# Two cross-attention and MoE layers: the second layer's scores in two half-sets per tile, and the last MoE's first eight expert pairs issued among the attention's last steps

**Profile.** The page is one execution under the profiler, slowest core; times in us unless marked ns, Lnnn a source line. Parts: engine busy times, 40 slices in busy tenths (PEclk is TensorE's granted clock), DMA queues, the critical chain, the costliest instruction groups (busy, mean ns, idle before and its releaser), DMA issues.

```text
span 581.0 us, 17324 instructions
## 1 busy us (share of the span) xinstructions
PE 492.7 (85%) x6026; PEld 367.0 (63%) x6026; DVE 376.0 (65%) x1148; ACT 320.8 (55%) x778; POOL 273.0 (47%) x325
## 2 busy tenths in 40 slices
PE   2899998999889539999986879998998888687887
PEld 1566776777667328999973556766776666454444
DVE  6569789897667523444433888889988647423355
ACT  3454655567536416666645447666675635645554
POOL 2534344553634724777775425443432209332455
PEclk9999999999979758999995799999999875579999
DMA  6118423321012112454445022010000000000112
GB/s 184 47 50 189 118 75 102 106 79 29 20 47 64 58 46 33 65 66 61 63 44 170 2 62 77 13 30 21 11 2 3 2 2 1 2 0 1 38 43 69
DMA packets 50356, 30.39 MB, mean 52 GB/s; under 512 B 12128, under 2 KB 46688, under 8 KB 50272
## 3 DMA queue, kind: packets, MB, share of 16 engines
q1 hardware_dynamic: 32224, 17.23, 11.1%
q0 software_dynamic: 6640, 4.67, 6.0%
q10 hardware_dynamic: 11408, 7.38, 4.7%
HBM read 19.41 MB, written 9.85 MB: 50 GB/s over the span
## 4 chain that ended last, share of the span: by engine, by line
PE 64%; DVE 13%; issue 10%; ACT 7%; DMA 2%; POOL 2%; ACTq 1%; SPq 1%; DVEq 0%; POOLq 0%
PE f_H_ps L1022 8%; PE T_ps L802 8%; PE A_ps L815 7%; PE f_Y_ps L1031 6%; PE S_ps L791 6%; DVE maxes L551 4%; PE m_H_ps L1231 3%; PE Q_ps L708 3%; PE Q_ps L772 3%; PE S_ps L785 3%; PE Q_ps L697 2%; PE m_X_ps L1268 2%; PE m_X_ps L1215 2%; PE m_X_ps L1256 2%; PE X_ps L831 2%
## 5 line engine op out<-in xcount | busy, mean ns | idle before, releaser
L551 DVE TENSOR_REDUCE maxes<-S_ps 128x8 f32<-128x512 f32 x128 | 87.6, 684 | 49.2 <-PE S_ps L791 48.9
L385 POOL TENSOR_TENSOR k_blk<-kT,col_a 128x512 f32<-128x512 f32 x64 | 67.6, 1068 | 100.5 <-ACT kT L446 65.7
L488 ACT ACTIVATE probT<-T_ps 128x512 f32<-128x512 f32 x128 | 76.1, 595 | 48.2 <-PE T_ps L802 44.1
L802 PE MATMUL T_ps<-col_a,prob 128*128 128x128 f32 x512 | 84.6, 289 | 8.7 <-ACT probT L488 4.9
L559 DVE TENSOR_TENSOR prob<-S_ps,maxes 128x512 f32<-128x512 f32 x128 | 88.5, 691 | 4.4
L802 PEld LDWEIGHTS T_ps<-col_a,prob 128*128 128x128 f32 x512 | 58.2, 145 | 47.2 <-issue 37.6
L983 POOL DMA_INDIRECT x_mid<-f_out,f_rows x39 | 60.6, 1553 | 37.9 <-DVE f_out L956 37.0
L815 PEld LDWEIGHTS A_ps<-v_blk,probT 128*64 128x64 f32 x2048 | 65.7, 139 | 10.8 <-issue 10.7
L815 PE MATMUL A_ps<-v_blk,probT 128*64 128x18 f32 x2048 | 72.1, 213 | 0.0
L947 DVE TENSOR_TENSOR f_hid<-f_H_ps,f_b 128x512 f32<-128x512 f32 x39 | 27.0, 692 | 50.2 <-PE f_Y_ps L1031 39.3
L791 PE MATMUL S_ps<-k_blk,qT 32*64 32x256 f32 x1024 | 46.9, 423 | 5.5 <-DVE prob L559 4.7
(11 more groups left out here) (176 smaller groups left out, 916.7 us busy)
## 6 DMA issues: line engine op xcount, KB each, us to landing
f_w<-in_W ACTq DMA_DIRECT2D x16, 256.0 KB, 3.0
ctxT<-in_ctxT SPq DMA_DIRECT2D x12, 256.0 KB, 3.2
f_rows<-sorted_rows SPq DMA_DIRECT2D x39, 64.5 KB, 2.0
out<-m_final SPq DMA_DIRECT2D x32, 64.0 KB, 1.5
x_all<-in_x SPq DMA_DIRECT2D x6, 256.0 KB, 5.3
x_mid<-x_all SPq DMA_DIRECT2D x6, 256.0 KB
x_all<-x_mid SPq DMA_DIRECT2D x6, 256.0 KB, 3.6
ctxT<-in_ctxT SPq DMA_DIRECT2D x8, 128.0 KB, 2.4
```

Source lines behind the costliest of these rows:

```text
L385: nc.gpsimd.tensor_tensor(k_blk[:, t % 2, :, :, :], kT[:, g.at(R), t - g.first, :].rearrange("p (b k) -> p b k", b=2).unsqueeze(2).to_broa ...
L488: nc.scalar.activation(probT[:, t % 2, 4 * h:4 * h + 4, :], T_ps[:, :, :], ACT.Exp, scale=SCALE).then_inc(probT_ready, 1)
L551: nc.vector.tensor_reduce(maxes[:, t % 2, h, :, :], half_of(h), X, ALU.max).then_inc(max_ready, 1)
L802: last = nc.tensor.transpose(T_ps[:, j, :], pair, ident[:, :])
```

**Old kernel.**

| | before |
|---|---|
| median of three runs | 583.38 us (580.41 to 584.18) |
| profiled execution, its own time | 583.38 us, span 581.0 us |
| TensorE matmul busy | 492.7 us (85%) |
| VectorE busy | 376.0 us (65%) |
| ScalarE busy | 320.8 us (55%) |
| GpSimd busy | 273.0 us (47%) |

**Task.**

```python
x = x + tanh(g_xattn[0]) * L0_xattn(layernorm(x), ctx, ctx, mask)   # 16 heads of 8
x = x + tanh(g_ffn[0])   * L0_ffn(layernorm(x))                      # top-1 of 8 experts
x = x + tanh(g_xattn[1]) * L1_xattn(layernorm(x), ctx, ctx)          # 16 heads of 8, no mask
x = x + tanh(g_ffn[1])   * L1_ffn(layernorm(x))                      # top-2 of 16 experts

# L1_ffn: per sequence, capacity 8 slots in each expert
gate_probs = softmax(x @ w_router)                 # 16 logits
top_k_probs, indices = top_k(gate_probs, 2)
buf[expert, slot] = x                              # slot by rank, dropped past capacity
o = (silu(buf @ w_gate) * (buf @ w_fc)) @ w_proj   # hidden 64
y = sum_k top_k_probs[k] * o[indices[k], slot[k]]
```

**Patch.**

1. In the second layer a tile's scores are issued as two sets of four products, one for each PSUM buffer; a set waits only for the reader of its own buffer, and the first set stands one iteration earlier. VectorE waits for each set by itself.
2. The routing steps of the second layer's last groups get earlier iteration numbers.
3. The first eight expert pairs of the last MoE, and all 32 moves, are steps of the second attention's lists: 16 moves four to an iteration in iterations 63 to 66, then a pair and two moves in each of iterations 67 to 74. The rings of one-hot matrices get eight places for four, and PSUM buffers are assigned anew.
4. The router's softmax of the last three groups is made by one subtraction, one exponential and one sum for all their tiles, where each tile had an exponential of its own.

```diff
+MOVES_AT = 2 * NT - 1
+EXPERTS_AT = MOVES_AT + NT // 8
+RAISE_AT = EXPERTS_AT + 5
+SINGLY = 7
+ONE_BY_ONE = GROUPS[SINGLY].first
+ALL_RAISED = ONE_BY_ONE + SINGLY + 2
...
+            steps = [(exp(1), tiles, shift(0)), (keep_logits, groups, settled(6, 9, short)), (avT_out, groups, tail(2)), (q_out, groups, head(-2 if masked else -3)),
+                     (keep_ranks, groups, settled(7 if masked else 8, 12, short)), (v_out, late_units, unit_head(-1)), (k_out, late, head(-3 if masked else -4)),
+                     (exp(0), tiles, shift(-1)), (r_xnT_out, groups, settled(5, 8, short)), (xnT_out, groups, head(-4)), (normed, tiles, shift(-8)), (r_normed, units, lambda u: settled(4, 7, short)(u.group))]
             if not masked:
-                steps += [(raise_, groups, lambda g: g.last + 12 if g.last + 12 < 2 * NT else 2 * NT + 13)]
-            run(steps + hook["scalar"](act))
+                steps += [(raise_, groups[:SINGLY], tail(12)), (raise_last, [None], lambda _: RAISE_AT)]
+            run(hook["first_scalar"](act) + steps + hook["scalar"](act))
...
-                    dve.wait_ge(scored, t + 1)
+                    dve.wait_ge(scored, 2 * t + h + 1)
...
+            def lower_last(_):
+                at = slice(ONE_BY_ONE, NT)
+                dve.wait_ge(top_ready, NT)
+                nc.vector.tensor_tensor(raised_last[:, :, :], r["logits"][:, at, :],
+                                        r["top"][:, at, 0:1].to_broadcast([P, NT - ONE_BY_ONE, E1]), ALU.subtract).then_inc(lowered, 1)
+
+            def sum_last(_):
+                dve.wait_ge(raised_done, ALL_RAISED)
+                nc.vector.tensor_reduce(r["total"][:, ONE_BY_ONE:NT], raised_last[:, :, :], X, ALU.add).then_inc(summed, 1)
...
-            steps = [(norm_shift, groups, head(-9)), (r_norm_shift, groups, settled(4, 7) if masked else tail(6)), (maximum(0), tiles, shift(-1)), (subtract(0), tiles, shift(-1)), (maximum(1), tiles, shift(-1)), (subtract(1), tiles, shift(-1)),
-                     (divide, units, unit_end(1)), (add, groups, tail(3)), (r_stat, units, lambda u: u.group.last + 4 + (u.k if u.group.own <= LAST_GROUPS else 0) if masked else unit_tail(4)(u)), (stat, units, unit_head(-12))]
+            steps = [(norm_shift, groups, head(-9)), (r_norm_shift, groups, settled(4, 7, short)), (maximum(0), tiles, shift(-1)), (subtract(0), tiles, shift(-1)), (maximum(1), tiles, shift(-1)), (subtract(1), tiles, shift(-1)),
+                     (divide, units, unit_end(1)), (add, groups, tail(3)), (r_stat, units, lambda u: u.group.last + 4 + (u.k if u.group.own < short or lag(u.group) > 1 else 0)), (stat, units, unit_head(-12))]
             if masked:
-                steps += [(choose, groups, settled(6, 11)), (rows, groups, settled(7, 12)), (mask, groups, head(-4))]
+                steps += [(choose, groups, settled(6, 11, short)), (rows, groups, settled(7, 12, short)), (mask, groups, head(-4))]
             else:
-                steps += [(slots, groups, tail(13)), (top, units, lambda u: u.group.last + 9 + u.k), (assign, groups, tail(11))]
+                steps += [(slots, groups, settled(9, 13, short)),
+                          (top, units, lambda u: u.group.last + 9 + u.k if u.group.own < short else settled(6, 9, short)(u.group)),
+                          (assign, groups, settled(7, 11, short)),
+                          (lower_last, [None], lambda _: RAISE_AT - 1), (sum_last, [None], lambda _: RAISE_AT + 1)]
             run(steps + hook["vector"](dve))
...
                 nc.tensor.matmul(Q_ps[:, 0:g.n, :], w["wq"][:, :], xnT[:, 0:g.n, :], start=True, stop=True).then_inc(q_made, 1)
 
+            def score_half(h):
+                def step(t):
+                    g = GROUP_OF[t]
+                    u = t - g.first
+                    pe.wait_ge(qT_ready, g.i + 1)
+                    pe.wait_ge(kblk_ready, t + 1)
+                    wait(pe, shifted, 2 * t - 1 + h)
+                    for b in range(2):
+                        for q in (2 * h, 2 * h + 1):
+                            rows = slice(q * 32, (q + 1) * 32)
+                            last = nc.tensor.matmul(S_ps[h][b * S:(b + 1) * S, q % 2, 0:HQ * S], qT[rows, g.at(R), u, b * S:(b + 1) * S],
+                                                    k_blk[rows, t % 2, b, :, :], start=True, stop=True,
+                                                    skip_group_check=True, tile_position=(q * 32, b * S))
+                    last.then_inc(scored, 1)
+                return step
+
...
                 last.then_inc(y_made, 1)
 
-            score_ahead = (score, tiles, shift(-1))
-            steps = [score_ahead, (turn_probs(1), tiles, shift(0)), (attend, tiles, shift(1)), (logit, groups[:7], settled(6, 9) if masked else tail(9)),
-                     (turn_av, groups, tail(2)), (project_q, groups, head(-2)), (output, groups, tail(3)),
-                     (logit, groups[7:], settled(6, 9) if masked else tail(9)),
-                     (rank if masked else rank_slots, groups, settled(7, 12) if masked else tail(12)), (project_v, late_units, unit_head(-1)), (project_k, late, head(-3)),
-                     (turn_probs(0), tiles, shift(-1)), (turn_r, groups, settled(5, 8) if masked else tail(8)), (turn_x, groups, head(-4))]
-            run(steps + hook["tensor"](pe))
+            score_ahead = (score if masked else score_half(1), tiles, shift(-1))
+            steps = [score_ahead, (turn_probs(1), tiles, shift(0)), (attend, tiles, shift(1)), (logit, groups[:7], settled(6, 9, short)),
+                     (turn_av, groups, tail(2)), (project_q, groups, head(-2 if masked else -3)), (output, groups, tail(3)),
+                     (logit, groups[7:], settled(6, 9, short)),
+                     (rank if masked else rank_slots, groups, settled(7 if masked else 8, 12, short)), (project_v, late_units, unit_head(-1)), (project_k, late, head(-3 if masked else -4)),
+                     (turn_probs(0), tiles, shift(-1)), (score_half(0), [] if masked else tiles, shift(-2)), (turn_r, groups, settled(5, 8, short)), (turn_x, groups, head(-4))]
+            run(hook["first_tensor"](pe) + steps + hook["tensor"](pe))
...
+    RING = 8
...
+    silu = space.take("m1_silu", [P, 2, N])
+    hid = space.take("m1_hid", [P, 2, N])
+    outT = [space.take("m1_outT0", [P, NB, E1, CAP]), late.take("m1_outT1", [P, NB, E1, CAP])]
     prob = late.take("m1_prob", [P, NT])
-    silu = late.take("m1_silu", [P, 2, N])
-    hid = late.take("m1_hid", [P, 2, N])
-    outT = late.take("m1_outT", [P, B, E1, CAP])
...
-    O_ps = [ps(f"O_ps{n}", [P, 512]) for n in range(2)]
-    T_ps = [X_ps[0][:, n, 0:3 * P] for n in range(2)]
-    Y_ps = [X_ps[1][:, n, 0:D] for n in range(2)]
+    T_ps = [ps(f"T_ps{n}", [P, 3 * P]) for n in range(2)]
+    O_ps = [X_ps[1][:, n, 0:N] for n in range(2)]
+    Y_ps = [X_ps[0][:, n, 0:D] for n in range(2)]
...
-    def stages(move, experts, back):
-        for c in range(PARTS):
-            for q in range(PAIRS):
-                if c + 1 < PARTS:
-                    for t in range(TURNS):
-                        move((c + 1) * K + q * TURNS + t)
-                experts(c * PAIRS + q)
-                if c > 0:
-                    for t in range(TURNS):
-                        back((c - 1) * K + q * TURNS + t)
-        for t in range(K):
-            back((PARTS - 1) * K + t)
+    def buffer(t):
+        return t % 2 if t < K else 0
+
+    def second_half(experts, back):
+        for q in range(PAIRS):
+            experts(PAIRS + q)
+            for t in range(TURNS):
+                back(q * TURNS + t)
+        for t in range(K, NT):
+            back(t)
...
     def move_tensor(eng):
         def move(t):
             if t < 2:
                 eng.wait_ge(done["shifted"], 4 * NT)
-                eng.wait_ge(done["probT_ready"], 4 * NT)
             eng.wait_ge(done["r_xn_ready"], NT + t + 1)
             eng.wait_ge(matrix, t + 1)
-            wait(eng, moved_out, t - 1)
+            wait(eng, moved_out, t - 1 if t < K else t)
...
             if n == 0:
                 eng.wait_ge(weights_in, 16 * 3)
-                eng.wait_ge(done["slots_known"], NG)
+                eng.wait_ge(done["probT_ready"], 4 * NT)
+                eng.wait_ge(done["divided"], units_to(2 * NG - 1))
...
+                eng.wait_ge(done["slots_known"], NG)
...
+        half = NT // 2
+
+        def move_at(t):
+            return MOVES_AT + t // 4 if t < half else EXPERTS_AT + (t - half) // 2
+
+        def matrix_at(t):
+            return MOVES_AT - 7 + t if t < 8 else move_at(t) - 1
+
+        def expert_at(n):
+            return EXPERTS_AT + n
+
+        sooner = [t for t in range(NT) if (t % 4 < 2 if t < half else t % 2 == 0)]
+        later = [t for t in range(NT) if t not in sooner]
+        pairs = range(E1 // 2)
 
         hooks[1].update(
+            first_scalar=lambda act: [(moves[1](act), sooner, move_at)],
```

(111 more changed lines are left out.)

19 lines of the change are left out of this document (7 added, 12 removed).

**After the run.** New time over old: 1.018, so slower.

The changed kernel takes 593.52 us (median of 12 runs), the kernel before 582.98 us (12 runs): a ratio of 1.018 (95% interval 1.014 to 1.022). The stretch that was to become shorter, the drain (from the attention's last output product to the first back), did so; the second layer's attention became longer by more.

A forecast was written before the change was run, and what follows sets the result against it. TensorE and VectorE were taken as nearly full in the attention, then routing chain before expert pairs as the path. About 13.5 us there, 3 for split scores and 1 for joint softmax: 17.5 off 583.4, or 566 us, between 554 and 577.

The forecast's parts named there:

- The step that failed: Second layer's attention: split scores act on VectorE's wait for scores; 3 us counted, as TensorE does the same products in order.
- 7 us for the layer: Second layer's attention: VectorE's wait for scores, 4.8 us in 80 us, taken as about 7 us over some 120 us.
- The step that held: Between the attention's last output product and the second half's first products: pairs run beside the routing chain, 18.5 of 52.7 us won.
- its 34.2 us: Stretch behind the attention: eight iterations of two moves, one up and one down product set, 4.28 us each at half clock.
- The term that was too small: Before the pairs: 16 first moves, 9.8 us at the half clock, charged 5 us because TensorE and VectorE idle there.
- The 1 us booked for the joint softmax: Stretch behind the attention: the joint softmax takes small pieces out of it, put at 1 us.
- The strongest counter-case: Stretch behind the attention: in-order lists make pairs and routing chain wait for each other, 66 us for 52.7, time 596; slower 0.04.

**Why the prediction was wrong.**

**The main cause.** Splitting a tile's eight score products into two sets of four took TensorE's overlap away. Eight products in eight places of the array run side by side and take 0.69 us; four in four places take 0.66 us, and a second set that starts after the first has ended adds its whole time. In 15 of the layer's 32 tiles transposes stand between the two sets. Score products rose from 20.45 to 33.55 us over the second layer's attention, with the same number of instructions, on the engine that was busy for 90% of it (129.8 of 144.7 us). That attention became 24.7 us longer, and the drain, the stretch behind it in which the last groups are routed, gave back only 17.4. The experiment that shows the cause moved the first set so that the second follows at once, and left all else of the change: 585.1 us, 0.996 of the kernel before, where the change has 593.5 and 1.018. With the scores issued whole again, and the projections of queries and keys and the key blocks back at their old iterations, the kernel took 580.3 us (0.991). Put on the kernel before by itself, with the earlier projections and key blocks that it asks for and the router's norm an iteration later, the split made it 1.035 of its time (606.5 us).

**The step that failed: the split was booked as a gain of 3 us.** The prediction said that VectorE waits for scores and that TensorE "must still do the same products in order", and so counted a part of that wait as won. The products are the same; their time is not, because it had been the time of products running side by side, and the sum put the loss of that at nothing. The row that shows it was there: a tile's 16 score records have a mean of 423 ns and take 0.69 us together. TensorE's wait for VectorE's probabilities, whose making frees the score buffers and which the split was to loosen, did fall, from 5.3 to 1.1 us over the attention. But VectorE's wait for the scores, from which the gain was to come, went from 15.7 to 31.8 us, so the bound lay with TensorE (waits in us, times, longest; three rows before, two after):

```profile
PE S_ps L791 <- DVE prob L559: 4.4, 8, 0.8
PE T_ps L802 <- DVE prob L559: 0.9, 2, 0.6
DVE maxes L551 <- PE S_ps L791: 15.7, 20, 3.8
PE T_ps L847 <- DVE prob L576: 1.1, 2, 0.6
DVE maxes L568 <- PE S_ps L814: 31.8, 20, 4.8
```

The prediction also took that wait too small: 4.8 us in 80 us of attention became 7 us for the layer, where the trace before has 15.7.

**The clock made the loss larger, and why it fell is open.** In eleven tiles at full clock the change costs 3.2 us, 0.29 us a tile, which makes some 9 us over the layer (an estimate from these tiles). Most of the rest goes with the clock, for which the prediction had no term in the attention: there TensorE is at 1.2 GHz for 33.9 us where before it was for 3.8, and at that clock a transpose set of 0.66 us takes 1.11. The 30.1 us more would cost some 15 us if TensorE were busy throughout (an estimate). Of the 30.1 us 6.6 lie at the attention's start, where the clock had not yet come back from its fall between the two layers; the split alone with the later norm had it back before its attention began.

In the change and in the split alone with the later norm the clock then falls at the same tile, at 403.8 and 401.1 us, for 13.7 us in both. But it isn't shown that separate sets cause this fall. The clock stays at 1.00 at that tile in the kernel with whole scores and the projections at their old iterations; with whole scores and the earlier projections, in a run of 590.1 us, it fell there too (0.62 from 404 to 408 us), behind the same two waits of TensorE (0.45 and 0.62 us; in the change 0.47 and 0.62). So the earlier projections, which the split asks for, may be what lets it fall; no run has separate sets without them. Nor do they always do so: with the sets adjacent, in a run of 591.9 us, it fell just behind that tile (0.53 from 408 to 412 us), and with the split alone and the router's norm at its old iteration it stayed at 1.00 there. The earlier projections also make TensorE wait 4.7 us in the attention for ScalarE's copies of the values, where before it waited 0.9. What in the activity decides isn't settled: TensorE was busy for 2.91 of the 4 us before the fall (400 to 404), and the kernel before was busy for 2.81 of the 4 us from 392 to 396 and kept its clock. The Trainium skill, "TensorE: Matmul & The Clock Gate", section "A second HAM failure mode: psum-queue depth-cycling", tells of a kernel whose clock swung because TensorE idled briefly and often between groups of products. The trace agrees as far as no long pause stands before the fall; it does not show why this stretch falls and the other does not.

**The step that held: the drain, its size in part by luck.** The prediction took 18.5 us off the stretch between the attention and the second half, because pairs and moves run beside the routing chain. Measured from the last output product to the first back it went from 52.5 to 35.1 us, 17.4 us, and with whole scores to 33.9, 18.6 us. The fear that pairs and chain would add up in the in-order lists (66 us) did not come true. But the stretch of the prediction began one output product too early (478.25 us; the last ended at 481.2), and its 34.2 us were eight iterations that fill TensorE at the half clock. In the trace the mean clock of the 35.1 us is 0.80 and TensorE is busy for 29.4 of them; the products were cheaper than booked, and steps of the routing chain stood on the path instead (before two of the moves TensorE waits 1.2 and 2.3 us for ScalarE).

**The term that was too small: the first moves.** Putting 16 moves and the earlier routing into the attention's last iterations was charged with 5 us. With whole scores the attention took 8.5 us longer than before, all of it in tiles 24 to 31, and the outputs behind it 1.7 us, so about 10 us. A part was a wait of one engine's list for another's: VectorE stood 4.1 us at one-hot matrices that GpSimd had not begun, TensorE then idled 2.0 us, and the clock fell for 6.9 us (3.4 before). With VectorE's part one iteration later the kernel took 575.2 us, the fastest of this study, and those tiles 38.5 us for 42.7. The 1 us booked for the joint softmax was not measured by itself.

**The strongest counter-case was sought in the wrong place.** It was looked for in the drain, whose mechanism was sound. The part with the small booked gain carried the large loss, because TensorE was the full engine there and the price of a split set on it was never read.

**Alone and within the change.** The split costs 3.5% alone (2.6 to 4.5) and, by the two ratios 1.018 and 0.991, some 2.7% within the change; each has an uncertainty of half a per cent or more, so they don't contradict each other. The traces agree up to tile 24: from tile 0 to there the attention took 18.6 us longer than before with the split alone and the later norm, and 19.7 with the whole change. Tile 0 of the second layer stands 2.4 to 5.5 us later in every changed kernel whose stretches are told here, partly before any changed instruction; this stays open.

**What to carry to other kernels.**

Before cutting a group of small products in two, read how long the whole group takes beside one of its products: if the group takes little more, the pieces will each take nearly as long as the whole, unless they follow one another directly. When work goes into another stage's in-order lists, set the consumer's step an iteration behind the producer's, since one early step blocks all that stands behind it on that engine. And cost an added microsecond on a full TensorE at both clocks: here the estimate is 9 us for the products at full clock and up to 15 us for the time at 1.2 GHz, though what let the clock fall was not found.

**What the runs showed of the hardware.**

- Score products of 32 rows by 64 columns: eight in eight places 0.69 us, four in four places 0.66 us (0.59 us from one start to the next instruction's), and two adjacent sets of four 0.69 us. At 1.2 GHz a set of four took 1.13 us.
- The granted clock fell at the same tile in three different programs: the change (403.8 us) and the split alone with the later norm (401.1 us), for 13.7 us in both, and whole scores with the earlier projections (0.62 from 404 to 408 us). Each time TensorE had waited about 0.46 and 0.62 us just before. In the three programs with the projections at their old iterations the clock was 1.00 there, one trace of each.
- Over the attention the three programs with separate sets were at 1.2 GHz for 32.5 to 34.4 us; the kernel before was for 3.8 us, and the two with whole scores and the old projections for 10.2 and 3.4 us (one trace of each). The three have the earlier projections too, so which of the two it goes with isn't shown.
